# The residual add of two product stages moves from GpSimd to VectorE

## What was changed

GpSimd no longer adds the residual. VectorE does, at the end of each finish slot, with the same waits: for the store that used this `y` buffer before, and for the gate's product. The aggregation of statistics, which stood before the gate's product on VectorE, now stands between that product and the add. The start values of two semaphores are set by VectorE.

```diff
@@ GpSimd
-                pool.sem_inc(y_set, Y_AHEAD)
-                for buf in range(2):
-                    pool.sem_inc(y_stored[buf], STORED_AHEAD)
...
                     if s.has(3):
                         power(1 - j % 2, s.group(4))
-                    b = j % 2
-
-                    pool.wait_ge(y_stored[b], (it * (SLOTS // 2) + ((quarter - 1) * (EG // 2) + j // 2)) * 16 + STORED_AHEAD)
-                    pool.wait_ge(gated_set, s.group(1) + GATED_AHEAD)
-                    nc.gpsimd.tensor_tensor(y[b][:], gate[b][:], x_in[j][:], ALU.add).then_inc(y_set, 1)
@@ VectorE
                 dve.sem_inc(gated_set, GATED_AHEAD)
+                dve.sem_inc(y_set, Y_AHEAD)
+                for buf in range(2):
+                    dve.sem_inc(y_stored[buf], STORED_AHEAD)
...
                         normalise_x(1 - b, buf, s.place(1), act_share(quarter))
-                    if s.has(3):
-                        aggregate(1 - b)
                     dve.wait_ge(z_done, s.group(1) + Z_AHEAD)
                     dve.wait_ge(gate_set, s.group(1) + GATE_AHEAD)
                     flat = gate[b][:].rearrange("p k c -> p (k c)")
                     nc.vector.tensor_tensor(flat, bank_z[b][:], flat, ALU.mult).then_inc(gated_set, 1)
+                    if s.has(3):
+                        aggregate(1 - b)
+                    dve.wait_ge(y_stored[b], (it * (SLOTS // 2) + ((quarter - 1) * (EG // 2) + j // 2)) * 16 + STORED_AHEAD)
+                    dve.wait_ge(gated_set, s.group(1) + GATED_AHEAD)
+                    nc.vector.tensor_tensor(y[b][:], gate[b][:], x_in[j][:], ALU.add).then_inc(y_set, 1)
```

## The computation

```python
def _tri_mul(z, outgoing, ...):
    zn = _layer_norm(z, ln_in_w, ln_in_b)
    a = sigmoid(zn @ w_ag + b_ag) * (zn @ w_ap + b_ap)
    b = sigmoid(zn @ w_bg + b_bg) * (zn @ w_bp + b_bp)
    if outgoing:
        p = einsum('bijc,bkjc->bikc', a, b)
    else:
        p = einsum('bjic,bjkc->bikc', a, b)
    p = _layer_norm(p, ln_out_w, ln_out_b) @ w_z + b_z
    g = sigmoid(zn @ w_g + b_g)
    return p * g
for idx, outgoing in enumerate((True, False)):
    z = z + _tri_mul(z, outgoing, ...)
```

## The kernel as it stood

| | |
|---|---|
| time, median of 3 runs (lowest to highest) | 4813.82 us (4812.94 to 4814.64) |
| the profiled execution's own time, and its span | 4800.12 us, 4797.9 us |
| busy, share of the span: PE, DVE, ACT, POOL | 89%, 69%, 79%, 31% |

### Profiler output for the unedited kernel

The page is one execution under the profiler, slowest core; times in us unless marked ns, Lnnn a source line. Parts: engine busy times, 40 slices in busy tenths (PEclk is TensorE's granted clock), DMA queues, the critical chain, the costliest instruction groups (busy, mean ns, idle before and its releaser), DMA issues. The chain is left out here.

```text
span 4797.9 us, 117425 instructions
## 1 busy us (share of the span) xinstructions
PE 4275.9 (89%) x31264; PEld 3921.6 (82%) x31264; DVE 3296.4 (69%) x12005; ACT 3777.1 (79%) x8002; POOL 1485.1 (31%) x2612
## 2 busy tenths in 40 slices
PE   7999999999999999997999758999769995699987
PEld 6999999999999999997777658888758884698886
DVE  5666666666666666664989606877879992288888
ACT  6999999999999999996989725666669993377666
POOL 2111111111111111111444303444544440155445
PEclk8999999999999999999999879999989997899999
DMA  3444344444444444444588789999537787899973
GB/s 84 107 107 106 105 107 106 106 106 106 107 107 105 106 106 106 106 106 115 147 222 221 204 256 294 307 312 300 166 119 211 228 244 223 262 319 312 307 252 115
DMA packets 908883, 843.09 MB, mean 176 GB/s; under 512 B 65441, under 2 KB 822689, under 8 KB 904609
## 3 DMA queue, kind: packets, MB, share of 16 engines
q1 hardware_dynamic: 908704, 841.22, 59.8%
HBM read 471.87 MB, written 234.88 MB: 147 GB/s over the span
## 5 line engine op out<-in xcount | busy, mean ns | idle before, releaser
L242 DVE TENSOR_REDUCE at_row_max<-at_bank_s 128x2 f32<-128x512 f32 x1024 | 707.1, 690 | 692.2 <-PE at_bank_s L379 662.4
L404 PE MATMUL at_banks_o<-at_v_one,at_pT 128*128 128x99 f32 x8192 | 1069.8, 273 | 0.0
L404 PEld LDWEIGHTS at_banks_o<-at_v_one,at_pT 128*128 128x128 f32 x8192 | 1000.0, 191 | 1.0 <-ACT at_pT L319 0.2
L319 ACT ACTIVATE at_pT<-at_bank_sT 128x512 f32<-128x512 f32 x1024 | 614.9, 601 | 171.2 <-PE at_bank_sT L391 171.1
L332 ACT ACTIVATE at_packed<-at_parts 32x512 fp32r<-32x512 f32 x1024 | 643.7, 629 | 15.1
L211 POOL TENSOR_TENSOR at_x_bias<-at_x_res,at_proj_bias 128x256 f32<-128x256 f32 x256 | 186.5, 729 | 1313.3 <-DMA at_x_res<-in_x 1313.3
L391 PE MATMUL at_bank_sT<-at_packed 128*128 128x256 f32 x2048 | 520.7, 336 | 0.1
L379 PE MATMUL at_bank_s<-at_packed 96*128 96x256 f32 x2048 | 480.2, 316 | 8.7 <-DVE at_row_max L242 5.4
L325 ACT ACTIVATE at_packed<-at_bank_kq 32x256 fp32r<-32x256 f32 x1024 | 383.4, 374 | 17.2 <-PE at_bank_kq L415 1.9
L427 PE MATMUL at_bank_kq<-at_zT,at_w 128*128 128x256 f32 x1024 | 285.6, 402 | 91.2 <-ACT at_packed L325 88.2
L391 PEld LDWEIGHTS at_bank_sT<-at_packed 128*128 128x128 f32 x2048 | 330.4, 192 | 13.5 <-ACT at_packed L325 0.3
(11 more groups left out here) (200 smaller groups left out, 10711.9 us busy)
## 6 DMA issues: line engine op xcount, KB each, us to landing
at_packed<-at_parts SPq DMA_DIRECT2D x2048, 64.0 KB, 2.0
ab<-po_ab_out SPq DMA_DIRECT2D x16, 4096.0 KB, 24.1
to_a_in<-ab SPq DMA_DIRECT2D x128, 512.0 KB, 6.3
to_b_in<-ab SPq DMA_DIRECT2D x128, 512.0 KB, 7.3
ab<-pi_ab_out SPq DMA_DIRECT2D x16, 4096.0 KB, 24.3
ti_a_in<-ab SPq DMA_DIRECT2D x128, 512.0 KB, 6.3
ti_b_in<-ab SPq DMA_DIRECT2D x128, 512.0 KB, 7.3
at_x_in<-in_x SPq DMA_DIRECT2D x256, 128.0 KB, 2.2
```

The lines of the kernel that those rows point to most:

```text
L242: nc.vector.tensor_reduce(row_max[s.buf(0)][:, :, h], bank_s[:].rearrange("p (t k) -> p t k", t=QT), AX_X, ALU.max).then_inc(row_max_set, 1)
L319: nc.scalar.activation(pT[s.buf(-1)][pair][:, t, :, :].rearrange("p h q -> p (h q)"), bank_sT[t][:], ACT.Exp, scale=SCALE).then_inc(p_set, 1)
L404: last = nc.tensor.matmul(banks_o[:, q, h * O_COLS:(h + 1) * O_COLS], pT[s.buf(-2)][h // 2][:, t, h % 2, q * P:(q + 1) * P], v_one[s.buf(- ...
```

## Forecast, written ahead of the run

VectorE was taken to bound the finish alone, TensorE the quarters with products. A 38 us loss less a 22 us gain gave 16 us more, lowered to 12 for an eased queue: 4826 us, between 4786 and 4874.

## On the chip

Change in run time: +1.1%.

The changed kernel takes 4865.32 us, median of 4 runs (4855.17 to 4871.65), against 4813.38 us (4800.09 to 4814.64): a ratio of 1.0112, 95% interval 1.0087 to 1.0137, slower by about 52 us. Its profiled execution took 4867.45 us, with a span of 4865.7 us.

What follows compares the result with a forecast made beforehand.

Steps and rivals of the forecast that it cites:

- 1.10 us of contention: Finish alone: GpSimd's add stretches VectorE's four normalisations from 1.11 to 2.21 us; moving the add removes this.
- 0.35 us a slot: Finish alone: net gain after VectorE takes the add at about 0.7 us; 22 us over 64 slots of both stages.
- VectorE would stand in the store's wait: Quarters with products: VectorE waits in order for the y buffer's store, delaying normalisations, TensorE's transposes, products and loads.
- VectorE's wait for x: Quarters with products: 31.9 us of waiting for x, some of it to be replaced by the store's wait.
- part of the wait is absorbed: Quarters with products: VectorE's list for two slots, about 9.4 us of 10.3 available, leaves room for part of the wait.
- 0.4 us for each of 96 pairs of slots: Quarters with products: estimated cost of the store's wait and late transposes, 38 us more in all.
- Its case for the other side: Stores land sooner or VectorE's room absorbs the wait; only the 22 us gain remains, 4792 us; chance of faster 0.32.
- an eased queue: Quarters with products: a slower pair of slots eases the queue, lowering the net loss from 16 to 12 us.

## Afterwards

### Why the kernel got slower, and which step of the prediction missed

The main cause: the add's wait for the store of its y buffer came to an engine that has other work behind it. With two y buffers the store of two slots ago often has not landed when the add is due: it shares its queue with 1 MB of loads a slot, and from issue to landing it takes 7.5 us in the median of the loaded quarters, against 2.0 us in the finish alone, which has no such loads. GpSimd could wait; VectorE, in order, holds the next group's normalisations, and TensorE, in order too, stops before their transposes. VectorE waited 48.7 and 48.4 us for stores in the two stages, and the loaded quarters, the three of each stage in which products and finish run together, became 45.4 and 35.4 us longer. The finish alone, the last run of slots of each stage, became 15.4 us shorter in each, so that 50 of the measured 52 us are accounted for. With four y buffers the changed kernel took 4769.3 us instead of 4865.3, its loaded quarters 480.7 and 479.3 us (before the change 479.7 and 485.9). With the wait put on VectorE and the add left on GpSimd, the kernel before took 4919.7 us instead of 4812.8, more than the changed kernel lost, for a reason that is not shown.

Point by point:

- The prediction said that in the finish alone VectorE bounds, that GpSimd's add costs its four normalisations 1.10 us of contention, and that this goes. Right: 2.21 us became 1.11 us, and no single normalisation took over 0.38 us, where some had taken 1.45 us. The Trainium skill, in "SBUF — State Buffer", section "Who interferes with whom", has VectorE in a two-port mode and GpSimd take one shared pair of ports by an exclusive lock, the second one blocked for the whole instruction; the trace agrees, as the stall of 1.10 us is near the 1.27 us of GpSimd's add and not a share of it.
- It put the gain at 0.35 us a slot, 22 us in all. Too small, by 9 us: 15.4 us in each stage, 30.8 us, 0.48 us a slot. It took no notice of the new order. With the aggregation ahead of the gate's product the finish took 141.9 us, so the move of the add gives 8.8 us a stage and the order 6.6 us. The move alone is thus 17.6 us, 4 us under the forecast. With the aggregation between the product and the add, the add starts 0.89 us after the product's start with 0.3 us of other work in between; without it, 0.76 us after with nothing in between.
- It said that VectorE would stand in the store's wait in the loaded quarters, that transposes would come late and the products and loads behind them. Right, and each link is in the trace: 1.79 us of wait, then 0.73 and 1.09 us of TensorE's gaps. Right too that VectorE's wait for x, 31.9 us in the incoming stage, would be replaced: it is gone.
- It said that part of the wait is absorbed, as VectorE's list for two slots takes about 9.4 of 10.3 us. Both sizes were off. The 9.4 us are the busy time before (387.4 us for 48 pairs of slots) and two adds of 0.66 us, and they still hold the contention with GpSimd's add, which the prediction took off in the finish alone. Measured are 376.1 us, 7.8 us a pair, and a pair lasted 10.0 us before (479.7 / 48). So VectorE had more room than it took, and the wait came through all the same: TensorE's idle time grew by 55.6 us for 97.1 us of waits, and the wait of 1.79 us came back as 1.82 us of gaps. Room that lies behind the normalisations does not help the transposes that wait for them; this last reason is read from the order of the list and was not tested by itself.
- It sized this at 0.4 us for each of 96 pairs of slots, 38 us. This is the step that missed: the loaded quarters became 80.8 us longer, 0.84 us a pair. It has two parts. TensorE's idle time came to 55.6 us more (31.7 and 23.9), 0.58 us a pair. The other 25.2 us (13.7 and 11.5 of longer busy time for the same matmuls) was absent from the sum: after some of the gaps the granted clock falls to 1.2 GHz for a while. By the clock's records that was so for 44 and 38 us of the loaded quarters, against 7 and 10 us before, and 10 and 10 us with four buffers. These 65 us more at half the clock would cost 32 us if TensorE were busy all the time (an estimate), and 25 were measured.
- It spread the cost over every pair of slots; GpSimd had waited 41 times in the 48 pairs of the incoming stage. VectorE's waits came in 22 and 23 of 96 slots a stage, but were longer, 2.2 and 2.1 us in the mean where GpSimd's had been 1.5 us (62.0 / 41). In between, as from 4319 to 4333 us, TensorE's slots ran in 4.55 to 4.75 us, where the loaded quarters of the kernel before took 5.0 us a slot (479.7 us for 96 slots). That a late TensorE lets the queue drain, so that the next stores land in time, fits this but was not tested.
- Its case for the other side was that VectorE's room absorbs the wait and only the finish's gain is left. It didn't happen: 48 us of waits stayed in each stage. The run with four buffers shows what it would have been worth, 4769 us, below the 4792 us given.
- The forecast of 4826 us was 39 us short of the measured 4865 us: 43 us too little for the loaded quarters and 4 us taken off for an eased queue, against 9 us of gain left uncounted (43 + 4 - 9 = 38, by the two profiled executions). Only the 9 us hid some of the error. No run shows the eased queue by itself.

### What to carry to other kernels

When work moves to another engine, its waits move too; ask of each what stands behind it in the new engine's list. A wait that is free on an idle engine (62 and 65 us in two stages on GpSimd, and 3 us of gain when deeper buffers removed it) can cost more than the whole move gains on one that feeds TensorE, and a deeper ring of buffers for the output takes it away: the same move with four buffers instead of two was a gain of 44 us. When work moves, the contention moves as well: a busy time that was measured beside the old neighbour is not the one to add to. When TensorE gets gaps, count the clock beside the gap: here 25 us on top of 56.

### What the runs showed of the hardware that was not expected

- The clock can fall behind short gaps, but does not always. Gaps of 0.73 and 1.09 us within 2.5 us, in a stretch otherwise full, were followed by 16 matmuls in 3.54 us instead of 2.05. A longer pair, 42 us earlier in the same trace, was not: the 16 matmuls took 2.15 us, at a granted clock of 1.00 over these 5 us:

```profile
4295.90 0.66 PE L1153 MATMUL ti_bank_T<-ti_ident,ti_pn 128*128 128x128 f32 x4 [1.17 <-DVE ti_pn L1014]
4297.65 0.66 PE L1153 MATMUL ti_bank_X<-ti_ident,ti_xn 128*128 128x128 f32 x4 [1.09 <-DVE ti_xn L1020]
4298.21 2.15 PE L1143 MATMUL ti_bank_p<-ti_b_in,ti_a_in 128*128 128x128 f32 x16
```

```profile
4297.70:4302.70 5.00, 5.00 (x43) 4.86 (x44) 3.77 (x16) 2.81 (x5) 1.56 (x2) 1.00 1.01 337
```

Of VectorE's 22 and 23 waits for stores, 11 and 7 were followed by a fall of the clock, and every fall but the one at the start of each loaded stretch stood 1.7 to 4.7 us behind the end of such a wait. In the finish alone TensorE was busy 109 of 135 us, with a gap of 0.67 to 0.85 us in nearly each slot, at a granted clock of 1.00. What decides is not shown here. The Trainium skill, "TensorE: Matmul & The Clock Gate", section "HAM oscillation", describes falls of the clock behind waits for DMA, and "A second HAM failure mode: psum-queue depth-cycling" those behind frequent small idle times between groups of matmuls. The 3.54 against 2.05 us above are of the second kind; the gaps that cost nothing show that small idle times alone do not bring the fall.
- The conflict between VectorE and GpSimd runs the other way too, and for an add with two SBUF inputs: GpSimd's `ti_var_eps`, 0.20 us before, takes 0.55 us where it starts beside VectorE's add. In the finish alone, where an add runs on VectorE from 4746.59 to 4747.25 us, the timeline has on GpSimd:

```profile
4746.75 0.55 POOL L956 TENSOR_TENSOR ti_var_eps<-ti_mean_var,ti_eps 128x4 f32<-128x4 f32 x1 [2.18 <-DVE ti_mean_var L1008]
```

No engine waits for GpSimd in that stretch, and it is busy 50 of its 135 us. The same add that takes GpSimd 1.27 us takes VectorE 0.66 us.
